# Second graph convolution: bias additions moved behind VectorE's node sum, own rows normalised on ScalarE, x in four slots

## The diff under test

Each of the pieces acts inside the second convolution:

- x (`xo`, `xn`) is held in four slots and not two, its loads are placed one step earlier, and the loops of SyncE, GpSimd and VectorE are unrolled over four slots (`half` maps the other buffers to two).
- GpSimd's list is now bias additions, then gathers; the additions wait until VectorE's node sum of three steps before is done (`node_xh_done >= g - 2`).
- The normalisation of the own rows moves from VectorE (`norm_apply_dve`) to ScalarE, ahead of that of the node rows.
- VectorE's order goes from factors(5), add(4), scan(3), node_sum(5) to add(5), factors(6), scan(3), own_sum(6), node_sum(6), where the numbers are lags in steps. ScalarE's goes from relu(2), normalise(5), copy_turned(3), root(4), index(0) to normalise(6), relu(2), copy_turned(3), root(5), index(0). The stores go from lag 6 to lag 7. TensorE's list is unchanged: multiply(4), turn(3).

```diff
--- before.py
+++ after.py
@@ -1066,9 +1066,9 @@
             got = sem2("c2_got")
             mask_landed = sem2("c2_mask_landed")
             y_landed = sem2("c2_y_landed")
-            x_landed = sem2("c2_x_landed")
+            x_landed = sem4("c2_x_landed")
             yn_landed = sem4("c2_yn_landed")
-            xn_landed = sem4("c2_xn_landed")
+            xn_landed = [sem(f"c2_xn_landed_{n}") for n in range(8)]
             biased = sem("c2_biased")
             node_biased = sem2("c2_node_biased")
             relu_done = sem("c2_relu_done")
@@ -1104,10 +1104,10 @@
                 mask = tile("mask", [P, 2, ROWS], BF16)
                 yo = tile("yo", [P, 2, J, D])
                 yo_t = tile("yo_t", [P, 2, ROWS])
-                xo = tile("xo", [P, 2, ROWS])
+                xo = tile("xo", [P, 4, ROWS])
                 yn = tile("yn", [P, 4, J, D])
                 yn_t = tile("yn_t", [P, 4, ROWS])
-                xn = tile("xn", [P, 4, ROWS])
+                xn = tile("xn", [P, 8, ROWS])
                 sums = tile("sums", [P, 2, ROWS])
                 x1 = tile("x1", [P, 2, J, D])
                 x1n = tile("x1n", [P, 4, J, D])
@@ -1141,11 +1141,11 @@
 
                         def load_x(g, k, s, first):
                             if not first:
-                                sp.wait_ge(x_done, g - 1)
+                                sp.wait_ge(x_done, g - 3)
                             sp.dma_start(xo[:, s, :], block_rows(x_dst, g)).then_inc(x_landed[s], 16)
                             for n in range(2):
                                 if not first:
-                                    sp.wait_ge(node_done[n], g - 1)
+                                    sp.wait_ge(node_done[n], g - 3)
                                 sp.dma_start(xn[:, 2 * s + n, :], block_rows(ins["x"], 2 * g + n)
                                              ).then_inc(xn_landed[2 * s + n], 16)
 
@@ -1162,7 +1162,7 @@
                             for n in range(2):
                                 sp.dma_start(block_rows(x2_bare, 2 * g + n), flat(xhn[:, 2 * s + n])
                                              ).then_inc(node_xh_stored[2 * s + n], 16)
-                        ring_loop(sp, NG, 2, [(2, load), (3, load_x), (6, store)])
+                        ring_loop(sp, NG, 4, [(2, load_x), (2, half(load)), (7, half(store))])
                         all_landed(sp, h_stored, NG)
                         all_landed(sp, xh_stored, NG)
                         all_landed(sp, node_h_stored, NB)
@@ -1177,6 +1177,9 @@
                             gather(pool, ys, idx, s, y1_table, got[s])
 
                         def add_bias(g, k, s, first):
+
+                            if not first or s == 3:
+                                wait_on_pool(pool, node_xh_done, g - 2)
                             wait_on_pool(pool, x_landed[s], 16 * (k + 1))
                             pool.tensor_tensor(jd(xo[:, s, :]), jd(xo[:, s, :]), across(rows["L0_gnn_b2"][:, :]),
                                                ALU.add).then_inc(biased, 1)
@@ -1185,7 +1188,7 @@
                                 t = jd(xn[:, 2 * s + n, :])
                                 pool.tensor_tensor(t, t, across(rows["L0_gnn_b2"][:, :]), ALU.add
                                                    ).then_inc(node_biased[n], 1)
-                        ring_loop(pool, NG, 2, [(1, fetch), (3, add_bias)])
+                        ring_loop(pool, NG, 4, [(4, add_bias), (1, half(fetch))])
 
                     @block.vector
                     def _(dve):
@@ -1203,24 +1206,25 @@
                                                    ALU.add).then_inc(scanned, 1)
 
                         def add(g, k, s, first):
+                            h = s % 2
                             dve.wait_ge(x_mm, g + 1)
                             dve.wait_ge(biased, g + 1)
-                            if not first:
+                            if not (first and s < 2):
                                 dve.wait_ge(xh_done, g - 1)
-                            dve.tensor_tensor(flat(x1[:, s]), psum[5][:, :], xo[:, s, :], ALU.add).then_inc(x_done, 1)
+                            dve.tensor_tensor(flat(x1[:, h]), psum[5][:, :], xo[:, s, :], ALU.add).then_inc(x_done, 1)
                             for n in range(2):
                                 dve.wait_ge(node_mm[n], g + 1)
                                 dve.wait_ge(node_biased[n], g + 1)
-                                if not first:
+                                if not (first and s < 2):
                                     dve.wait_ge(node_h_done, g - 1)
                                     dve.wait_ge(node_xh_done, g - 1)
-                                dve.tensor_tensor(flat(x1n[:, 2 * s + n]), psum[6 + n][:, :], xn[:, 2 * s + n, :],
+                                dve.tensor_tensor(flat(x1n[:, 2 * h + n]), psum[6 + n][:, :], xn[:, 2 * s + n, :],
                                                   ALU.add).then_inc(node_done[n], 1)
                             dve.wait_ge(x_done, g + 1)
-                            measure_rows(dve, stats[:, s], x1[:, s], 0)
+                            measure_rows(dve, stats[:, h], x1[:, h], 0)
                             for n in range(2):
                                 dve.wait_ge(node_done[n], g + 1)
-                                last = measure_rows(dve, stats[:, s], x1n[:, 2 * s + n], 2 + 2 * n)
+                                last = measure_rows(dve, stats[:, h], x1n[:, 2 * h + n], 2 + 2 * n)
                             last.then_inc(stats_done, 1)
 
                         def factors(g, k, s, first):
@@ -1232,11 +1236,8 @@
                             dve.wait_ge(scale_done, g + 1)
                             dve.scalar_tensor_tensor(shift[:, s, :], means(stats[:, s]), -1.0, scale[:, s, :], ALU.mult,
                                                      ALU.mult).then_inc(shift_ready, 1)
-                            dve.wait_ge(shift_ready, g + 1)
-                            if not first:
-                                dve.wait_ge(h_stored[s], 16 * k)
-                            norm_apply_dve(dve, ho[:, s], x1[:, s], scale[:, s, 0:J], shift[:, s, 0:J]
-                                           ).then_inc(h_done, 1)
+
+                        def own_sum(g, k, s, first):
                             dve.wait_ge(h_done, g + 1)
                             if not first:
                                 dve.wait_ge(xh_stored[s], 16 * k)
@@ -1251,7 +1252,7 @@
                                 last = dve.tensor_tensor(flat(xhn[:, 2 * s + n]), flat(hn[:, 2 * s + n]),
                                                          flat(x1n[:, 2 * s + n]), ALU.add)
                             last.then_inc(node_xh_done, 1)
-                        ring_loop(dve, NG, 2, [(5, factors), (4, add), (3, scan), (5, node_sum)])
+                        ring_loop(dve, NG, 4, [(5, add), (6, half(factors)), (3, half(scan)), (6, half(own_sum)), (6, half(node_sum))])
 
                     @block.scalar
                     def _(act):
@@ -1288,6 +1289,13 @@
 
                         def normalise(g, k, s, first):
                             act.wait_ge(shift_ready, g + 1)
+                            if not first:
+                                act.wait_ge(h_stored[s], 16 * k)
+                                act.wait_ge(xh_done, g - 1)
+                            for j in range(J):
+                                last = act.activation(ho[:, s, j, :], x1[:, s, j, :], ACT.Identity, bias=shift[:, s, j:j + 1],
+                                                      scale=scale[:, s, j:j + 1])
+                            last.then_inc(h_done, 1)
                             for n in range(2):
                                 if not first:
                                     act.wait_ge(node_h_stored[2 * s + n], 16 * k)
@@ -1296,7 +1304,7 @@
                                 last = norm_apply(act, hn[:, 2 * s + n], x1n[:, 2 * s + n], scale[:, s, c],
                                                   shift[:, s, c])
                             last.then_inc(node_h_done, 1)
-                        ring_loop(act, NG, 2, [(2, relu), (5, normalise), (3, copy_turned), (4, root), (0, index)])
+                        ring_loop(act, NG, 2, [(6, normalise), (2, relu), (3, copy_turned), (5, root), (0, index)])
 
                     @block.tensor
                     def _(pe):
```

## The program it belongs to

```python
def _sage_conv(x, src, dst, Wl, Wr, b, n_nodes):
    msgs = x[src]
    agg = jax.ops.segment_sum(msgs, dst, num_segments=n_nodes)
    cnt = jax.ops.segment_sum(jnp.ones((src.shape[0],), x.dtype), dst, num_segments=n_nodes)
    agg = agg / jnp.maximum(cnt, 1.0)[:, None]
    return agg @ Wl + x @ Wr + b
...
h = jnp.maximum(_layernorm(x, axis=-1), 0.0)
x = x + _L0_gnn_ref(h, edge_index, ...)          # the second _sage_conv is its last step
h = jnp.maximum(_layernorm(x, axis=-1), 0.0)
x = x + _L1_gnn_ref(h, edge_index, edge_attr_50, ...)
```

## The kernel as it stood

| what | value |
|---|---|
| time, median of 3 runs | 3819.0 us (3807.01 to 3821.93) |
| profiled execution, its time | 3813.46 us |
| its span in the trace | 3811.7 us |
| busy over the span: PE, DVE, ACT, POOL | 70%, 76%, 48%, 67% |
| stretch 1300 to 1400 us (second convolution), busy: PE, DVE, ACT, POOL | 77.71, 97.96, 61.99, 81.50 us |
| the same stretch: granted TensorE clock, DMA share, rate | 0.83, 0.98, 345 GB/s |
| 1200 to 1500 us, mean of one: reciprocal, shift (VectorE) | 214 ns, 279 ns |
| four turning matmuls of a tile group (1305.93 us on) | 0.60 us |
| four own normalisations on VectorE (1303.30 us on) | 1.11 us |

### One profiled run, no edit

How to read it: one execution, slowest core, us unless ns; L and a number is a source line. 1 busy time by engine, 2 the same in 40 slices (tenths; PEclk the granted TensorE clock), 3 DMA queues, 4 the chain that set the end, 5 groups by cost and what they waited for, 6 DMA issues and landing times. The chain is left out here.

```text
span 3811.7 us, 61986 instructions
## 1 busy us (share of the span) xinstructions
PE 2654.5 (70%) x13260; PEld 2010.5 (53%) x13260; DVE 2894.5 (76%) x6864; ACT 1839.1 (48%) x4372; POOL 2567.7 (67%) x2374
## 2 busy tenths in 40 slices
PE   4666317767667777677888858888877888861554
PEld 1333116666667776555555536666654555540443
DVE  8888327777689999699999968888866667746554
ACT  0555226766555666467676744444444555540000
POOL 0466337777588888587888846777766777750777
PEclk9889659999978888787777779889888999985555
DMA  8666997777689999777777766777774555542554
GB/s 151 173 203 197 111 71 227 221 228 221 196 284 341 344 340 347 237 234 249 248 248 248 253 219 228 259 267 264 260 242 130 164 163 162 162 124 46 166 160 128
DMA packets 719687, 811.84 MB, mean 213 GB/s; under 512 B 239080, under 2 KB 434078, under 8 KB 719596
## 3 DMA queue, kind: packets, MB, share of 16 engines
q1 hardware_dynamic: 625292, 660.32, 58.0%
q0 software_dynamic: 69056, 150.30, 12.8%
q10 hardware_dynamic: 25248, 0.20, 0.7%
HBM read 440.93 MB, written 395.29 MB: 219 GB/s over the span
## 5 line engine op out<-in xcount | busy, mean ns | idle before, releaser
L236 POOL DMA_INDIRECT l_hs<-h_table,l_idx x392 | 403.2, 1029 | 167.8 <-issue 113.4
L2578 POOL DMA_INDIRECT out<-l_o,l_row x196 | 217.9, 1112 | 163.3 <-DVE l_o L2621 105.8
L236 POOL DMA_INDIRECT c_xs<-x_table,c_idx_a x196 | 184.9, 943 | 155.7 <-ACT c_idx_b L972 96.2
L598 POOL DMA_INDIRECT sorted_edges<-sort_edge_in,sort_place_u x196 | 199.0, 1015 | 134.8 <-DMA sort_edge_in<-edge_rows 60.6
L1876 POOL DMA_INDIRECT out<-l_ot,l_out_idx x196 | 218.6, 1115 | 68.5 <-issue 57.0
L2178 POOL DMA_INDIRECT by_source<-sc_line,sc_place_u x196 | 212.9, 1086 | 69.9 <-issue 67.5
L236 POOL DMA_INDIRECT c_ys<-y_table,c_idx x196 | 203.2, 1037 | 82.8 <-issue 47.7
L236 POOL DMA_INDIRECT sc_xs<-x_table,sc_idx x196 | 188.0, 959 | 76.7 <-issue 58.4
L236 POOL DMA_INDIRECT c_xd<-x_table,c_idx_b x196 | 185.8, 948 | 59.8 <-issue 59.1
L1325 PE MATMUL bank<-w_L_gnn_W2l,c_sums 128*128 128x128 f32 x392 | 134.0, 437 | 130.2 <-DVE c_sums L1202 130.2
L461 DVE CUSTOM_DVE_ANT_0 sc_picked<-bank,sc_onehot_lo 128x392 f32<-128x392 f32 x196 | 109.5, 566 | 136.0 <-PE bank L489 131.0
(11 more groups left out here) (346 smaller groups left out, 9395.0 us busy)
## 6 DMA issues: line engine op xcount, KB each, us to landing
c_xn<-x SPq DMA_DIRECT2D x196, 256.0 KB, 6.1
x_table<-l_x SPq DMA_DIRECT2D x147, 256.0 KB, 3.4
x_table<-x SPq DMA_DIRECT2D x49, 512.0 KB
y_table<-c_yn SPq DMA_DIRECT2D x98, 256.0 KB, 4.7
c_yn<-y_table SPq DMA_DIRECT2D x98, 256.0 KB
h_table<-c_hn SPq DMA_DIRECT2D x98, 256.0 KB, 6.9
x_bare<-c_xhn SPq DMA_DIRECT2D x98, 256.0 KB, 6.8
l_xn<-x_bare SPq DMA_DIRECT2D x98, 256.0 KB, 4.2
```

The lines of the kernel that those rows point to most:

```text
L236: pool.indirect_dma_start(into[:, s, j, :], None, table_ap, bass.IndirectOffsetOnAxis(ap=idx[:, s, j:j + 1], axis=0)).then_inc(done, 16)
L598: pool.indirect_dma_start(sorted_edges, bass.IndirectOffsetOnAxis(ap=place_u[:, s, a:a + 1], axis=0), edge_in[:, s, a, :], None).then_inc( ...
L2578: pool.indirect_dma_start(out, bass.IndirectOffsetOnAxis(ap=row[:, s, j:j + 1], axis=0), o[:, s % 2, j, :], None).then_inc(written[s % 2], 16)
```

## Timing with the edit

The edit hardly moved the run time (+0.50%).

The changed kernel took 3832.15 us (median of 11, 3819.79 to 3841.12) against 3809.29 us (median of 11) for the kernel before in the same comparison: ratio 1.0050, 95% interval 1.0033 to 1.0067, so slower by 13 to 26 us; the medians are 22.9 us apart. The profiled execution took 3841.12 us, the longest of the eleven, and its span is 3839.2 us.

The account below looks back on a forecast made before the run. The prediction took VectorE's new order, with its cycles over ScalarE and TensorE, to bound the second convolution: 49 x 0.67 = +33 us for steps and about +4 us for the deeper pipeline, from 3819 to 3855 us, range 3815 to 3885.

Parts of the forecast that it names:

- the deeper pipeline: At the second convolution's pipeline: the later lags add part of a step, about +4 us.
- the order will bind: On VectorE in the second convolution: busy sum falls to about 7.7 us a step, but order, not work, binds.
- A step of 11.0 us: In the second convolution: each of 49 steps goes from 10.33 to about 11.0 us, +33 us in all.
- The cycle over TensorE: Second convolution: add, own products, node products, turn, scan, own sum, node sum take 10.9 us, with handovers 11.1.
- The cycle over ScalarE: Second convolution: add and statistics, factors, ScalarE's 4.8 us normalising own and node rows, handovers, two node sums: 10.7 us.
- The transfers, 98% busy: DMA engines in the second convolution: 98% busy, so no more than about 2% of the stage, 10 us, can be gained.
- Free node sums: On VectorE: without GpSimd's bias additions beside them, node sums fall from 1.48 us each; two free ones take 1.4 us.

## Review

### Why the prediction had the right direction and the wrong size

**The main cause of the outcome.** The changed kernel is slower because its second convolution ends later behind its last scan: the stretch from the last scan to the next layer (the drain) grew from 20.1 to 34.3 us, while the step stayed at 10.33 and 10.36 us. The add now runs two iterations behind the scan and not one, so three iterations are left behind the last scan and not two, and each still passes from the factors through 4.7 us of ScalarE to the node sum. With the order and lags of before put back and all else of the change kept, the drain was 21.3 us and the time 3810.95 us, level with 3811.43 us for the kernel before. The later lags account for about 9 of the 14.2 us and ScalarE's longer share for about 5: the lags alone, put into the kernel before, made the drain 28.8 us, and with the own rows alone back on VectorE the changed kernel's was 29.7 us. That last kernel was level with the kernel before too (3811.91 us), as its step was 10.14 us and paid for its drain.

**What the prediction said.** 3855 us from 3819, +36 us, as about +33 us of longer steps and about +4 us for the deeper pipeline; range 3815 to 3885 us, and 0.70 for slower by over 0.5%. Measured: 3832 us against 3809, +23 us (13 to 26 us by the interval, 0.33 to 0.67%, so right at the edge of that 0.5%). The direction held and the time lies in the range, but partly by luck: the sum was 1.4 to 2.9 times too large, and its two terms were far off in opposite directions.

**Step by step.**

- *VectorE's work falls, but the order will bind.* Right. VectorE's busy share fell from 98% to 69% (its work was put at 7.7 us a step and came to about 7.2), and the scan waits 2.9 us a step for TensorE. With the new lags alone in the kernel before, the step rose to 10.96 us and the time by 39 us, so the order does cost what the prediction feared; the other parts of the change pay for it.
- *A step of 11.0 us (+33 us).* This is the term that failed. The steps cost +1.3 us in all. The cycle over TensorE was put at 10.9 us, 11.1 with handovers, and the trace has 10.4. From the add to the scan the sum came out (7.5 us in both, though it was 2.5 us and not 2.9 from the start of the node products to that of the turn, and then 0.9 us and not 0.6 to the scan). Behind it the error lies: 1.3, 0.7 and 1.4 us for scan, own sum and node sums, and 0.2 us of handovers on top, make 3.6 us, and the trace has 1.20, 0.58 and 1.20 us from start to start, 3.0. Full durations were summed where VectorE starts the next instruction before the last has ended, and the handovers were put on top of a chain whose starts already held them. The cycle over ScalarE was put at 10.7 us and is 10.4. Against a step of 10.33 us, an error of 0.6 us in 11 is the whole term.
- *The deeper pipeline adds part of a step (+4 us).* Also mis-sized: the drain grew by 14.2 us, and the fill (first to second scan) gave back 1.7. The last add went from 5.1 to 13.4 us behind the last scan, and the last node sum from 9.6 to 15.4 us behind that add. The prediction took one more step in the pipeline for a fraction of a step. But the cycle over ScalarE is a latency, not work, so an iteration with nothing to scan takes nearly as long as a full one (two adds of the drain start 10.4 us apart).
- *The transfers, 98% busy, leave 2% of the stage to gain at most, 10 us.* False, though nothing of the sum hung on it. With the own rows on VectorE and TensorE turning before it multiplies, the changed kernel's step fell to 9.35 us and the time to 3773.55 us, 38 us under the kernel before, with the transfers at 375 to 385 GB/s and a share of 1.01 to 1.04. The Trainium skill, Perfetto Trace Analysis, section "Identifying the Most-Contended Engine", says that the occupancy of the 16 DMA engines misleads and that the use of the HBM's bandwidth is to be looked at instead. The traces agree as to the occupancy, with 344 GB/s at a share of 0.99 in the changed kernel and 385 at 1.04 in this one.
- *Free node sums of 0.7 us each.* Right: 1481 ns before, 688 after. Without GpSimd's wait for the node sum its additions fell on the own sum (1815 ns and not about 670), and the kernel took 3898.59 us. The Trainium skill, SBUF — State Buffer, section "Who interferes with whom", states that a VectorE instruction with two SBUF inputs contends with a GpSimd instruction that reads SBUF, and one with at most one, outside the two-port performance modes, does not. The trace agrees: the node adds, with one input from PSUM, took 679 ns in the changed kernel, where they ran beside such GpSimd additions, and 681 ns in the kernel before, apart from them.

**What stays open.** In the traces the stage accounts for 13.8 us, which lies inside the measured 13 to 26 us (19 us by the ratio of 1.0050), but the medians are 22.9 us apart. In the six other kernels the change of the stage and that of the medians agree within 5 us. The first layer behind it, whose code is the same in all eight kernels, took from 684 to 699 us by their traces (699 in the changed kernel, 689 before), with long and short ones in no relation to what was changed. The traced execution of the changed kernel is also the longest of its eleven. So the 9 us left may be scatter; no run isolates them.

### What to carry to other kernels

When engines in fixed order pass a step around, write down every cycle (who must end before whom, over which engine) and measure it from start to start in the trace, not as a sum of durations; where two cycles are nearly equal, shortening one alone gives little (0.06 and 0.22 us here, 1.01 us together). Count what a later lag costs in the drain as whole iterations at the latency of the longest cycle, and set it against what the steps gain. A nearly full engine or DMA share beside a step that is also a cycle proves no ceiling: look at which wait ends last.

### What the runs showed of the hardware beyond that

A tiny VectorE instruction can be held by GpSimd as long as a large one. In the changed kernel with the own rows back on VectorE and TensorE turning before it multiplies, the shift (128x12 elements, 0.17 us when alone) started while one GpSimd addition was running, and took 2.54 us, until the next two had ended as well:

```profile
1304.52 1.27 POOL L1184 TENSOR_TENSOR c_xo<-c_xo,b_L_gnn_b 128x512 f32<-128x512 f32 x1
...
1305.73 2.54 DVE L1237 SCALAR_TENSOR_TENSOR c_shift<-c_stats,c_scale 128x12 f32<-128x12 f32 x1
1305.75 2.48 POOL L1189 TENSOR_TENSOR c_xn<-c_xn,b_L_gnn_b 128x512 f32<-128x512 f32 x2
```

In that kernel TensorE's granted clock was 0.93 to 0.94 over 1100 to 1500 us, against 0.82 to 0.83 in the changed one (a mean of the levels 1.2 and 2.4 GHz). Its matmuls were the same, but they ran turn, own products, node products behind one wait for ScalarE. That order alone does not give the clock: with it and the own rows on ScalarE it was 0.83 to 0.86. TensorE idled 2.2 us a step before the turn in the one (72.6 / 33) and 2.7 us in the other (77.9 / 29); why the one was granted the higher clock was not tried.
